# Row counts bounded by rank for six routed experts, with weight pieces rounded a block ahead

### What does this kernel compute?

```python
x = x + _L0_xattn_ref(ctx_1024, ctx_1024, _layernorm(x), ...)
x = x + _L0_attn_ref(_layernorm(x), ...)
x = x + _L0_ffn_ref(_layernorm(x), ...)

def _ffn(x, w1, w2, w3):
    return jax.nn.silu(x @ w1.T) * (x @ w3.T) @ w2.T          # D 512, hidden 1024

for i in range(2):
    shared = shared + _ffn(xf, sw1[i], sw2[i], sw3[i])
logits = xf @ router_w.T + expert_bias                        # 8 experts
rw, sel = jax.lax.top_k(logits, 2)
rw = softmax(rw)
combine = einsum('tk,tke->te', rw, one_hot(sel, 8))
out = sum_e combine[:, e, None] * _ffn(xf, w1[e], w2[e], w3[e]) + shared
```

### Which lines change?

Four experts run dense instead of five, and six are gathered. The buffer of a gathered expert of rank r has room for `CAPS` rows, the bound above rounded to an even number: 170, 128, 102, 86, 74 and 64 for the ranks 2 to 7. Gathered experts now use the same `first` and `second` as the dense ones: weights stationary and the gathered tokens moving, so that a matmul of `first` has `n` columns; `second` has the tokens stationary, in one span of up to 128 rows, or two for the expert with 170. The fp32 transposes of hidden rows are gone. The order of the experts is set by `SEQ` (columns 0 to 3 dense, 4 to 9 gathered): dense, dense, 64, dense, 74, dense, 86, 170, 102, 128 rows. The fp16 weights lie in a ring of 14 pieces in place of two experts' worth of 12. The table `SPLITS` says behind which block of which expert VectorE splits a piece; ScalarE rounds that piece one block earlier. `second` follows `first` by three blocks in place of two, `hf` has four slots in place of two, and `hidden_hi` and `hidden_lo` come one block later in program order.

```diff
-ND = NS + 3
+ND = NS + 2
+CAPS = [2 * ((2 * TOK // (r + 1) + 1) // 2) for r in range(NE - NC, NE)]
+RING = 2 * PIECES + 2
+SEQ = [0, 1, 9, 2, 8, 3, 7, 4, 6, 5]
+SPLITS = {0: {1: [(0, 5), (1, 0)], 3: [(1, 1)], 4: [(1, 2)], 5: [(1, 3)], 7: [(1, 4)]},
+          1: {1: [(1, 5)], 2: [(2, 0)], 3: [(2, 1)], 4: [(2, 2)], 5: [(2, 3)], 6: [(2, 4), (2, 5)], 7: [(3, 0)]},
+          2: {1: [(3, 1)], 3: [(3, 2)], 4: [(3, 3)], 5: [(3, 4)], 7: [(3, 5)]},
+          3: {1: [(4, 0)], 2: [(4, 1)], 3: [(4, 2), (4, 3)], 4: [(4, 4), (4, 5)], 6: [(5, 0)]},
+          4: {0: [(5, 1)], 3: [(5, 2)], 4: [(5, 3)], 5: [(5, 4)], 6: [(5, 5)], 7: [(6, 0)]},
+          5: {0: [(6, 1)], 2: [(6, 2)], 3: [(6, 3)], 4: [(6, 4)], 5: [(6, 5), (7, 0)], 7: [(7, 1)]},
+          6: {0: [(7, 2)], 2: [(7, 3)], 7: [(7, 4)]},
+          7: {0: [(7, 5)], 2: [(8, 0)], 3: [(8, 1)], 4: [(8, 2)], 5: [(8, 3)], 6: [(8, 4)], 7: [(8, 5)]},
+          8: {0: [(9, 0)], 2: [(9, 1)], 4: [(9, 2)], 5: [(9, 3)], 7: [(9, 4)]},
+          9: {4: [(9, 5)]}}
...
+            def split_hi(e, k):
+                n = PIECES * e + k
+                f, j = divmod(n - RING, PIECES)
+                if n >= RING:
+                    act.wait_ge(s_H if j < 4 else s_h2, HB * f + (4 if j == 4 else HB))
                 act.wait_ge(s_wraw[k], 16 * e + 16)
+                nc.scalar.activation(slab(n)[0], landing[k], ACT.Copy, scale=WSC).then_inc(s_whi, 1)
...
+            for e in range(NX):                        # ScalarE
                 for b in range(HB):
                     i = HB * e + b
+                    silu(i, b % 4, tokens[e])
+                    if i > 0:
+                        hidden_hi(i - 1)
+                    if b == 2 and e - 1 in turn_of:
+                        rows_hi(e - 1)
...
+                    if e + 1 in turn_of:
+                        if b == (7 if e == 1 else 3):
+                            gathered_rows(e + 1, 0)
+                        elif b == 4 and tokens[e + 1] > P:
+                            gathered_rows(e + 1, 1)
+                    ahead, at = divmod(i + 1, HB)
+                    for f, k in SPLITS.get(ahead, {}).get(at, []):
+                        if f > 0:
+                            split_hi(f, k)
...
+            for e in range(NX):                        # VectorE
                 for b in range(HB):
                     i = HB * e + b
+                    product(i, b % 4, tokens[e])
+                    if i > 0:
+                        hidden_lo(i - 1)
+                    if b == 2 and e > 0:
+                        if e - 1 in turn_of:
+                            rows_lo_out(e - 1)
+                        else:
+                            combine(e - 1)
+                    if b == 6 and e - 1 in turn_of:
                         combine(e - 1)
                     if (e, b) in routing:
                         routing[e, b]()
+                    for f, k in SPLITS[e].get(b, []):
+                        split_lo(f, k)
...
+            def first(e, b):                           # TensorE
...
                 need(pe, s_h, i - 3)
...
                 for m in range(2):
+                    for w, xt in ((0, xh), (1, xh), (0, xl)):
                         for c in range(DC):
+                            last = mm(ps[:, b % 4, m * TOK:m * TOK + n], w13(e, m, c, b)[w], xt[:, c, 0:n],
+                                      start=(c == 0 and w == 0 and xt is xh), stop=(c == DC - 1 and xt is xl))
...
+            def second(e, b):
...
+                for q, (lo, hi) in enumerate(spans(e)):
+                    for h, w in ((hh, 0), (hh, 1), (hl, 0)):
+                        last = mm(ps[0:hi - lo, 4 + q, :], h[:, b % 4, lo:hi], w2(e, b)[w],
...
+            def expert(e):
+                for b in range(3, HB + 3):
                     if b < HB:
+                        first(e, b)
+                    elif e < NX - 1:
+                        first(e + 1, b - HB)
                     if (e, b) in routing:
                         routing[e, b]()
+                    if e + 1 in turn_of:
+                        if b == (6 if e == 1 else 3):
+                            gather(e + 1, 0)
+                        elif b == 4 and tokens[e + 1] > P:
+                            gather(e + 1, 1)
+                    if b == 5 and e - 1 in turn_of:
+                        if e + 1 in turn_of:
+                            pe.wait_ge(s_xgl, turn_of[e + 1] + 1)
+                        scatter(e - 1)
+                    second(e, b - 3)
```

More of the change, by code:

```diff
@@ L52 @@
 NX = NS + NE
-ND = NS + 3
+ND = NS + 2
 NC = NX - ND
+CAPS = [2 * ((2 * TOK // (r + 1) + 1) // 2) for r in range(NE - NC, NE)]
+WIDE = max(CAPS)
+OFFS = [sum(CAPS[:r]) for r in range(NC + 1)]
 HID = 1024
@@ L217, in perceiver_kernel, with spans, slab, turned @@
         landing = [wraw[:, k] for k in range(4)] + [wraw4[:], wraw5[:]]
[L220 to L224, removed]
+        tokens = [TOK if col < ND else CAPS[col - ND] for col in SEQ]
+        gathers = [e for e in range(NX) if SEQ[e] >= ND]
+        turn_of = {e: k for k, e in enumerate(gathers)}
+        def spans(e):
+            return [(q * P, min(tokens[e], q * P + P)) for q in range((tokens[e] + P - 1) // P)]
+        def slab(n):
+            n %= RING
+            if n < 2 * PIECES:
+                return wh[:, n // PIECES, n % PIECES], wl[:, n // PIECES, n % PIECES]
+            if n == 2 * PIECES:
+                return spare[:, 0], spare[:, 1]
+            return spare[:, 2], t2[:].rearrange("p c t -> p (c t)").bitcast(F16)
+        def turned(k):
+            return ps[:, 6 + k // 4, (k % 4) * P:(k % 4 + 1) * P].bitcast(F16)
+        def w13(e, m, c, b):
+            return [t[:, (c % 2) * HID + b * P:(c % 2) * HID + (b + 1) * P] for t in slab(PIECES * e + 2 * m + c // 2)]
+        def w2(e, b):
+            return [t[:, (b % 4) * D:(b % 4 + 1) * D] for t in slab(PIECES * e + 4 + b // 4)]
         s_x = [sem(f"s_x{b}") for b in range(TB)]
@@ L405, in _ @@
             sp.wait_ge(s_order, 1)
[L406 to L412, removed]
+            for e in range(NS, NX):
+                r = SEQ[e] - NS
+                routed = sp.value_load(order[0:1, r:r + 1], min_val=0, max_val=NE - 1)
+                for k in range(PIECES):
+                    sp.wait_ge(s_wlo, PIECES * e - PIECES + k + 1)
+                    load_piece(routed + NS, k)
             for b in range(TB):
@@ L556, in _ @@
                 nc.scalar.activation(t1h[:, 2 * h:2 * h + 2], cols(0)[:, 2 * h:2 * h + 2], ACT.Copy).then_inc(s_eva, 1)
[L557 to L558 removed]
+            split_hi(0, 1)
+            split_hi(0, 2)
             for c in range(DC):
@@ L592, in hidden_hi @@
-            def hidden_hi(i, slot):
+                nc.scalar.activation(sil[:, slot % 2, 0:n], ps[:, slot, 0:n], ACT.Silu, scale=1.0 / WSC)\
+                    .then_inc(s_sil, 1)
+            def hidden_hi(i):
+                slot, n = i % 4, tokens[i // HB]
                 act.wait_ge(s_h, i + 1)
                 need(act, s_h2, i - 3)
[L595 to L602, removed]
@@ L604, in expert, with gathered_rows @@
-            def expert(e, par):
+                nc.scalar.activation(hh[:, slot, 0:n], hf[:, slot, 0:n], ACT.Copy).then_inc(s_hh, 1)
+            def gathered_rows(e, step):
+                g, n = turn_of[e], tokens[e]
+                if n <= P:
+                    act.wait_ge(s_xg, g + 1 + (e > WIDE_AT))
+                    for bank, dst, count in ((6, xgh, s_xgh), (7, xgl, s_xgl)):
+                        nc.scalar.activation(dst[:, g % 2, :, 0:n],
+                                             ps[:, bank, 0:DC * n].rearrange("p (c t) -> p c t", t=n), ACT.Copy)\
+                            .then_inc(count, 1)
+                else:
+                    act.wait_ge(s_xg, g + 1 + step)
+                    dst, count = ((xgh, s_xgh), (xgl, s_xgl))[step]
+                    nc.scalar.activation(dst[:, g % 2].rearrange("p (a c) t -> p a c t", c=2)[:, :, :, 0:n],
+                                         ps[:, 6:8, 0:2 * n].rearrange("p a (c t) -> p a c t", t=n), ACT.Copy)\
+                        .then_inc(count, 1)
@@ L605, in expert, with rows_hi @@
+            def rows_hi(e):
+                g = turn_of[e]
+                act.wait_ge(s_h2, HB * e + HB)
+                need(act, s_cs, TB * g)
+                for q, (lo, hi) in enumerate(spans(e)):
+                    last = nc.scalar.activation(yh[0:hi - lo, q], ps[0:hi - lo, 4 + q, :], ACT.Copy, scale=1.0 / WSC)
+                last.then_inc(s_yh, 1)
+            for e in range(NX):
                 for b in range(HB):
                     i = HB * e + b
-                    silu(i, b % 4)
+                    silu(i, b % 4, tokens[e])
[3 more added lines that the diff above has]
+                        rows_hi(e - 1)
@@ L623, in _ @@
[L623 to L660, removed]
@@ L662, in _ @@
-            for r in range(NC):
-                gathered(r)
+                    if e + 1 in turn_of:
```

(240 more changed lines are left out.)

101 lines of the change are left out of this document (33 added, 68 removed).

### Where does the old version spend its time?

How to read it: one execution, slowest core, us unless ns; L and a number is a source line. 1 busy time by engine, 2 the same in 40 slices (tenths; PEclk the granted TensorE clock), 3 DMA queues, 4 the chain that set the end, 5 groups by cost and what they waited for, 6 DMA issues and landing times.

```text
span 845.8 us, 12575 instructions
## 1 busy us (share of the span) xinstructions
PE 822.5 (97%) x4614; PEld 455.7 (54%) x4614; DVE 675.7 (80%) x1005; ACT 489.1 (58%) x665; POOL 83.5 (10%) x116
## 2 busy tenths in 40 slices
PE   7899999999999999999999999998999999999997
PEld 7444444444444444444444444565777777755553
DVE  2988888888888888887888885699888667689992
ACT  1865665666565565666655654413746545578771
POOL 3242222222112221000000000000000000000000
PEclk9999999999999999999999999999999999999999
DMA  8998888888898778998788873604577457579930
GB/s 311 309 291 290 285 287 275 257 253 236 266 283 272 234 228 258 291 285 240 224 242 272 278 200 44 221 1 170 229 299 250 159 191 250 174 272 334 341 124 25
DMA packets 123702, 199.81 MB, mean 236 GB/s; under 512 B 106768, under 2 KB 106768, under 8 KB 108560
## 3 DMA queue, kind: packets, MB, share of 16 engines
q1 hardware_dynamic: 123664, 199.32, 72.9%
HBM read 173.08 MB, written 0.52 MB: 205 GB/s over the span
## 4 chain that ended last, share of the span: by engine, by line
PE 68%; DVE 18%; ACT 6%; issue 4%; DMA 3%; SPq 1%; DVEq 0%; ACTq 0%
PE ps L1146 20%; PE ps L1116 19%; PE ps L1296 11%; PE ps L1313 6%; PE ps L1388 5%; DVE cTl L711 4%; PE ps L1405 3%; DVE cNl L716 2%; ACT prob L486 2%; DMA rawN<-ctx_nat_dram 2%; DVE cm L722 2%; DVE t L868 2%; DVE pl L733 1%; ACT ph L483 1%; DVE acc L747 1%
## 5 line engine op out<-in xcount | busy, mean ns | idle before, releaser
L820 DVE SCALAR_TENSOR_TENSOR wl<-wraw,wh 128x2048 f16<-128x2048 f32 (+1 forms) x65 | 137.2, 2121 | 25.8 <-ACT wh L550 25.8
L1146 PE MATMUL ps<-cNh,pTh 128*128 128x512 f16 x392 | 148.6, 379 | 1.2 <-DMA pTl<-pl 1.2
L1146 PE MATMUL ps<-cNh,pTl 128*128 128x512 f16 x392 | 148.6, 379 | 0.0
L1146 PE MATMUL ps<-cNl,pTh 128*128 128x512 f16 x392 | 148.6, 379 | 0.0
L711 DVE TENSOR_TENSOR cTl<-rawT,cTh 128x896 f16<-128x896 f32 x112 | 121.0, 1121 | 4.2 <-ACT cTh L467 4.2
L716 DVE TENSOR_TENSOR cNl<-rawN,cNh 128x1024 f16<-128x1024 f32 x112 | 123.0, 1100 | 0.1
L480 ACT ACTIVATE alpha<-dm 128x1 f32<-128x1 f32 x56 | 11.4, 203 | 192.0 <-DVE dm L728 192.0
L550 ACT ACTIVATE wh<-wraw 128x2048 f16<-128x2048 f32 x60 | 113.2, 1902 | 11.9 <-PE ps L1146 10.0
L733 DVE TENSOR_TENSOR pl<-prob,ph 128x896 f16<-128x896 f32 x56 | 61.4, 1096 | 71.8 <-ACT prob L486 71.8
L467 ACT ACTIVATE cTh<-rawT 128x896 f16<-128x896 f32 x112 | 99.7, 944 | 1.9 <-DMA rawT<-ctx_t_dram 1.9
L471 ACT ACTIVATE cNh<-rawN 128x1024 f16<-128x1024 f32 x112 | 99.7, 942 | 1.4 <-PE ps L1146 0.9
(11 more groups left out here) (214 smaller groups left out, 1094.6 us busy)
## 6 DMA issues: line engine op xcount, KB each, us to landing
wraw<-wexp_dram SPq DMA_DIRECT2D x60, 1024.0 KB, 5.4
rawT<-ctx_t_dram SPq DMA_DIRECT2D x28, 1792.0 KB, 7.5
rawN<-ctx_nat_dram SPq DMA_DIRECT2D x28, 1792.0 KB, 11.5
land<-wmats_dram SPq DMA_DIRECT2D x8, 512.0 KB, 12.3
wts<-wmats_dram SPq DMA_DIRECT2D x2, 1024.0 KB, 9.5
pTh<-ph SPq DMA_TRANSPOSE x56, 3.1
pTl<-pl SPq DMA_TRANSPOSE x56, 3.4
rawN<-x_dram SPq DMA_DIRECT2D x2, 256.0 KB, 2.9
```

The source lines that it names most:

```text
L820: last = V.scalar_tensor_tensor(wl[:, par, k, a:b], landing[k][:, a:b], WSC, wh[:, par, k, a:b], ALU.mult, ALU.subtract)
L1146: last = mm(psO[:, b, :], p[:, t, b * P:(b + 1) * P], k[:, par, t], start=(t == 0 and p is pTh and k is cNh), stop=(t == KT - 1 and p is pTl))
```

### How long did it take before?

| | |
|---|---|
| median of 3 runs | 847.5 us (846.24 to 847.56) |
| the profiled execution | 847.55 us, its span 845.8 us |
| PE busy | 822.5 us, 97% of the span, 4614 matmuls |
| VectorE (DVE) busy | 675.7 us, 80% |
| ScalarE (ACT) busy | 489.1 us, 58% |
| HBM read | 173.08 MB, 205 GB/s over the span |
| granted TensorE clock, mean | 0.998 |

### Faster or slower?

The kernel now needs 1.8% less time.

The changed kernel takes 831.71 us (831.32 to 834.66), against 847.5 us (846.24 to 847.56) before. The ratio is 0.9822, with a 95% interval of 0.9807 to 0.9837, so it saves 15.1 us (13.8 to 16.4). Its profiled execution took 831.70 us, with a span of 829.9 us.

The account below looks back on a forecast made before the run. The prediction took TensorE to bound the expert stage. From 847.5 us it took off 26 us (24 of columns, 2 of waiting) and added 12 us of losses, giving 833.5 us; it predicted 833 us, range 825 to 843 us.

Parts of the forecast that it names:

- TensorE's columns: Expert stage: TensorE bounds it, at about 0.42 ns a column, 3.91 us a dense block and 31.3 us a dense expert.
- 24 us of columns: Expert stage: TensorE's work falls by some 24 us, from 247 us to 223 us.
- 2 us of waiting between the stretches: Expert stage: about 2 us of waiting between the two stretches, dense and gathered, goes away.
- 12 us of losses: Expert stage: 9 us lost to VectorE in short experts, 2 us for narrow matmuls, 1 us for a longer tail.
- 9 us on VectorE: Experts with 64, 74 and 102 rows: VectorE needs 16 to 19 us, TensorE 12 to 15; 9 us lost.
- Narrow matmuls: Gathered experts: matmuls of fewer than 128 columns may not go faster in proportion; 2 us added.
- strongest way to a slower kernel: Gathered experts: narrow matmuls keep 56 ns (17 us back), split waits add 12 us; 850 us. Slower had chance 0.07.
- The tail: End of the kernel: a longer tail of the last expert adds 1 us.
- The dense expert given up: Expert stage: one dense expert of 31.3 us becomes a gathered one of about 27.2 us.

### Why was the prediction right?

**What bounds the stage.** The prediction took TensorE's columns as the bound of the expert stage, and the trace bears it out. With 128 rows for all the five emptiest experts, in place of 128, 102, 86, 74 and 64, the changed kernel took 843.88 us instead of 831.71. These 12.2 us of the 15.8 us between the medians are the main part of the gain, and its cause is the smaller number of rows: a gathered expert runs with the tokens as the moving operand, so its matmuls have only as many columns as its rank allows it rows, and 24 of them take 0.93 us with 86 rows and 1.34 us with 128. The other parts keep this gain rather than make it. With the dense experts first the kernel took 841.09 us, with ScalarE rounding in the same block as VectorE's split 837.1 us. The lag of three blocks, the four slots of `hf` and the ring of 14 pieces were not tried alone.

**The sum.** The prediction set 24 us of columns and 2 us of waiting between the stretches against 12 us of losses and came to 833 us; 831.71 were measured. Between the third block of `first` and the last output the traces give 245.7 us before and 230.2 after. At 0.424 ns a column these stretches have about 241.1 us and 216.5 us of TensorE's work (an estimate from the counts and columns of the matmuls, without the few small ones of the routing). So the columns are worth about 24.6 us, as predicted, and the waits and other losses went from about 4.6 to 13.7 us, 9.1 more, where the prediction had 9 more up to the last output (11 added, 2 taken away). The 2 us of waiting between the two stretches were too many. PE was busy for 10.35 us of the 11.02 there, idle for 0.7 us, and in the whole stage before for 2.5 us:

```profile
746.62:757.64 11.02, 10.35 (x48) 4.50 (x47) 9.18 (x8) 9.16 (x7) 0.00 (x0) 1.00 0.72 240
```

**The step that failed: what is lost.** The prediction put 9 us on VectorE, whose splits would need 16 to 19 us in short experts where TensorE needs 12 to 15. VectorE was indeed busy for 16.05 of 16.88 us in the expert with 64 rows, but with VectorE splitting only half of the columns of 46 of the 60 weight pieces the kernel took 831.63 us, the same. In that expert alone it was 1.3 us shorter: there TensorE waits for VectorE's combine of the dense expert in front, which stands behind a split. Even all the waits of TensorE in the stage, whatever they were for, are 3.7 us. So the alternation with dense neighbours absorbs most of the splits; without it, with the dense experts first, these waits grew to 11.6 us. What the prediction gave up for VectorE was mostly lost elsewhere. Some 5 us went into changes between a stationary operand of 64 or 42 columns and a full one, shown by a kernel with 66 rows and with spans of 86 and 84, which took 826.4 us (5.3 us less by the medians, 4.9 in the stage of the profiled executions, with 0.1 us less of waits). 3.7 us were idle time of PE, 1.2 more than before, 1.1 of them in the first expert's routing and 1.6 in one wait of the expert with 64 rows. About 2 us are the 2.5 ns that every matmul has beside its columns, in 1152 short matmuls (worked out: 2.5 ns less 0.007 ns a column). The remaining 3 us or so of the 13.7 are not placed, nor are 2.1 of the 4.6 before. So the size of the loss came out right by luck: its cause was wrong.

**Narrow matmuls.** The prediction added 2 us in case they don't scale, and had their failure to scale as its strongest way to a slower kernel. They scale: 30 ns with 64 columns, 39 ns with 86, 45 ns with 102, 56 ns with 128. The Trainium skill, "TensorE: Matmul & The Clock Gate", section "Back-to-back issue gap", gives N / 2.4 + 2.5 ns for an isolated matmul and some 81 ns for 128 columns in a sustained stream. The formula fits all of these numbers within 1 ns, in a stream with a weight load for each matmul; the 81 ns do not, as 56 ns were measured.

**The tail.** It was to grow by 1 us and grew by 0.2 (5.7 to 5.9 us behind `yh`).

**The dense expert given up.** The prediction counted 31.3 us against 27.2 as a gain of 4. With five dense and five gathered experts the kernel took 831.3 us, no worse. From the trace, the dense expert took 5.6 us more than the one with 170 rows, but its two neighbours took 5.3 us less (4.3 and 1.0), without the switches to 42 rows, the scatter in 8 matmuls and the long gather: these use the 4 us up.

### What carries over to other kernels?

Where TensorE streams tokens past stationary weights, a tighter bound on the rows pays for most of the columns that it saves (12.2 us here for 16.4 us of columns), as long as the work that doesn't shrink with the rows (here 1 MB weight pieces to round and split) can run behind longer neighbours: alternate long and short stages, and test that by putting the short ones side by side. A busy share of 95% on a second engine does not show that it holds the first one up; halving its work does, and here it showed that it hardly does. Where a chain of waits names an operation that ended well before the wait did, look in the program for what else is waited for: here it was the freeing of an output bank. Look at each shape of stationary operand in the chain: two rows more can be cheaper than two fewer.

### What did the runs show of the hardware that was not expected?

A change between a stationary operand of 64 or 42 columns, or with 64 or 42 rows, and a larger one costs TensorE some 0.11 us each time. It shows as 0.77 us for 3 matmuls of 512 columns instead of 0.65, as 2.73 us for 24 of 256 instead of 2.62, and, in the scatter with 42 rows next to 128, where it changes back and forth, as 2.46 us for 8 instead of 1.75. Operands of 66, 74, 84, 86 and 102 columns did not cost it beside those of 128. Taking all such changes out saved 5.3 us by the medians and 4.9 in the profiled stage, where the rows of the chain promised 4.2 (4.4 less 0.2 for the added columns).

The Trainium skill, "TensorEngine Tiling (Array Packing)", section "Key Properties", says: "Changing tiling mode (not just tile) drains the TensorE", and the configurations that its section "Available Configurations" lists have tiles of 64 and 32. The border found here, between 64 and 66 columns, agrees with this; that it is the tiling mode which changes no trace here shows.
